# First layer's experts: earlier norms, seven shared batches ahead of the expert tiles, expert rows fetched inside the recurrence

## What was changed

The first attention's barrier goes. The norms of batches 0 to 6 are put between the steps of the last attention turn, the gate logits are formed batch by batch, and the shared expert's batch 0 and part of batch 1 stand between the instructions that choose the experts. Shared batches 2 to 6 follow ahead of the tiles, and only batch 7 comes behind them. Behind the tiles GpSimd fetches the expert rows of batches 0 and 1 before the recurrence, those of 2 and 3 while its first batch is prepared, and those of 4 to 7 one fetch in each step of turns 0 and 1. VectorE adds batch 0 before the barrier and batches 1 to 7 inside the recurrence. The constant `pick` is still loaded behind the barrier, but its conversion is no longer ahead of the recurrence's first batch. Buffers that now live longer got places of their own; the later barriers are renumbered.

```diff
-    sp.wait_ge(s_phase, 8)
-    sp.dma_start(*WEIGHTS1[0]).then_inc(s_weights1, 16)
+    sp.wait_ge(s_phase, 4)
+    sp.dma_start(*WEIGHTS1[0]).then_inc(s_pick, 16)
...
-    phase_end(pool, 0)
-
-
+    for b in range(B):
+        rsqrt(b, rstd, s_bvar, s_brstd)
+
+    pool.wait_ge(s_o, B)
...
-    for b in range(B):
-        rsqrt(b, rstd, s_bvar, s_brstd)
...
+    pool.nop().then_inc(s_phase, 1)
+
+    def gather_back(b, q, k):
+        if q == 0 and k == 0 and b >= 4:
+            pool.wait_ge(s_added, b - 3)
+        pool.indirect_dma_start(
+            out=back[:, b % 4, q, k, :], out_offset=None, in_=e_slots,
+            in_offset=bass.IndirectOffsetOnAxis(ap=row_id[:, k, b * TQ + q:b * TQ + q + 1], axis=0),
+            bounds_check=XT * P - 1, oob_is_err=False).then_inc(s_fetched[b], 16)
+
+    def gather_batch(b):
+        for q in range(TQ):
+            for k in range(TOPK):
+                gather_back(b, q, k)
+
     for par in range(2):
         pool.wait_ge(s_estore[par], 16 * (XG // 2 + par))
-    for b in range(B):
-        if b >= 4:
-            pool.wait_ge(s_added, b - 3)
-        for q in range(TQ):
-            for k in range(TOPK):
-                pool.indirect_dma_start(
-                    out=back[:, b % 4, q, k, :], out_offset=None, in_=e_slots,
-                    in_offset=bass.IndirectOffsetOnAxis(ap=row_id[:, k, b * TQ + q:b * TQ + q + 1], axis=0),
-                    bounds_check=XT * P - 1, oob_is_err=False).then_inc(s_back[b % 4], 16)
-    phase_end(pool, 1)
+    gather_batch(0)
+    gather_batch(1)
+    pool.wait_ge(s_phase, 4)
...
-    def turn(b, bg, par):
+    def turn(b, bg, par, backs=()):
         for e in range(DK):
+            if backs:
+                gather_back(backs[e // 8], (e % 8) // TOPK, e % TOPK)
...
     token_rstd(0)
     token_shift(0)
-    turn(0, None, 0)
-    with pool.Fori(0, B // 2 - 1) as i:
+    gather_batch(2)
+    gather_batch(3)
+    turn(0, None, 0, (4, 5))
+    turn(1, 0, 1, (6, 7))
+    turn(2, 1, 0)
+    with pool.Fori(1, B // 2 - 1) as i:
         turn(2 * i + 1, 2 * i, 1)
         turn(2 * i + 2, 2 * i + 1, 0)
...
+    phase_end(pool, 1)
     phase_end(pool, 2)
-    phase_end(pool, 3)
...
-    turn(B - 1, None, 1)
-    phase_end(act_e, 0)
...
+    last_turn(B - 1)
+    for b in range(B - 1):
+        turned_out(b, TURN_BANK[b])
...
+    silu(0, 0)
+    turned_out(B - 1, TURN_BANK[B - 1])
+    silu(0, 1)
+    silu(0, 2)
...
+    for n in range(3, SHT):
+        silu(0, n)
+    with act_e.Fori(1, B - 1) as b:
+        for n in range(SHT):
+            silu(b, n)
...
-    shared(0, B // 2)
-    act_e.wait_ge(s_actv, SHT * B // 2)
+    act_e.wait_ge(s_actv, SHT * (B - 1))
...
     act_e.wait_ge(s_eact, XT)
-    shared(B // 2, B)
-    phase_end(act_e, 1)
...
+    def last_turn(b):
+        statistics(0)
+        statistics(1)
+        normalise_b(0)
+        statistics(2)
+        normalise_b(1)
+        normalise_b(2)
+        reciprocals(b, 0)
+        statistics(3)
+        divide(b, 0)
+        normalise_b(3)
+        statistics(4)
+        normalise_b(4)
+        reciprocals(b, 1)
+        statistics(5)
+        divide(b, 1)
+        normalise_b(5)
+        statistics(6)
+        normalise_b(6)
+        add_output(b)
+
+    last_turn(B - 1)
+    statistics(B - 1)
...
+    def gate_up(b, n):
+        dve.wait_ge(s_silu, SHT * b + n + 1)
+        v.tensor_tensor(act[:, n, :], gated[:, n % 2, :], bank[:, 3 + 2 * (n % 2), :],
+                        ALU.mult).then_inc(s_actv, 1)
+
+    def add_shared(b):
+        dve.wait_ge(s_ye, b + 1)
+        hb = h[:, ds(b * TQ, TQ), :].rearrange("p q d -> p (q d)")
+        dve.nop().then_inc(s_apart, 1)
+        ch.link(v.tensor_tensor(hb, bank[:, 6, :], hb, ALU.add))
+        dve.nop().then_inc(s_yec, 1)
...
+    gate_up(0, 0)
+    gate_up(0, 1)
...
+    gate_up(0, 2)
...
     for k in range(TOPK):
+        gate_up(0, 3 + k)
         ch.link(v.tensor_reduce(top[:, :], from_left, AX, ALU.max))
         ch.link(v.tensor_tensor(as_high[:, :, :], from_left, top[:, :, None].broadcast_to(wide),
...
+    gate_up(0, 5)
     dve.wait_ge(s_total, 1)
     dve.wait_ge(s_setup, 7)
+    dve.wait_ge(s_routing, 16 * len(ROUTING))
...
+    add_shared(0)
+    gate_up(1, 0)
...
+    gate_up(1, 1)
...
     ch.link(last)
-    def shared(b, i=None, half=0):
+    for n in range(2, SHT):
+        gate_up(1, n)
+    add_shared(1)
+    with dve.Fori(2, B - 1) as b:
+        ch.enter(b - 2, 1)
         for n in range(SHT):
-            dve.wait_ge(s_silu, SHT * b + n + 1)
-            v.tensor_tensor(act[:, n, :], gated[:, n % 2, :], bank[:, 3 + 2 * (n % 2), :],
-                            ALU.mult).then_inc(s_actv, 1)
-        if i is not None:
-            for n in range(2 * half, 2 * half + 2):
-                combine(4 * i + n, i, n)
-        dve.wait_ge(s_ye, b + 1)
-        hb = h[:, ds(b * TQ, TQ), :].rearrange("p q d -> p (q d)")
-        dve.nop().then_inc(s_apart, 1)
-        ch.step(v.tensor_tensor(hb, bank[:, 6, :], hb, ALU.add))
-        ch.wait()
-        dve.nop().then_inc(s_yec, 1)
+            gate_up(b, n)
+        add_shared(b)
+    ch.leave(B - 3)
...
     rows_out(XT // 8, -1)
-    base1 = start1 + B // 2
-    def combine(b, i, n):
-        dve.wait_ge(s_back[n], 16 * TQ * TOPK * (i + 1))
-        dve.nop().then_inc(s_apart, 1)
+    for n in range(SHT):
+        gate_up(B - 1, n)
+    add_shared(B - 1)
+
+    def combine(b):
+        dve.wait_ge(s_fetched[b], 16 * TQ * (1 + TOPK))
         for k in range(TOPK):
             for q in range(TQ):
-                last = v.scalar_tensor_tensor(row(h, b * TQ + q), back[:, n, q, k, :],
-                                              weight[:, k, ds(b * TQ + q, 1)], row(h, b * TQ + q),
-                                              ALU.mult, ALU.add)
-            ch.link(last, apart=s_apart)
+                j = b * TQ + q
+                last = v.scalar_tensor_tensor(h[:, j, :], back[:, b % 4, q, k, :], weight[:, k, j:j + 1],
+                                              h[:, j, :], ALU.mult, ALU.add)
+            ch.link(last)
         dve.nop().then_inc(s_added, 1)
-    with dve.Fori(0, B // 4) as i:
-        ch.base, ch.n = base1 + 10 * i, 0
-        for half in range(2):
-            shared(B // 2 + 2 * i + half, i, half)
-    ch.base, ch.n = base1 + 10 * (B // 4), 0
-    phase_end(dve, 1)
-
-
-    dve.wait_ge(s_weights1, 16 * len(WEIGHTS1))
+    combine(0)
+    phase_end(dve, 0)
+
+
...
+    def pick_in():
+        dve.wait_ge(s_pick, 16)
+        v.tensor_copy(pick[:, :, :].rearrange("p e n -> p (e n)"), pick_f).then_inc(s_picked, 1)
+
+    def turn(b, bx, bg, par, extra={}):
         for e in range(DK):
                 FINISH[e](bg, 1 - par)
             if bx is not None and e in READY:
                 READY[e](bx, 1 - par)
+            if e in extra:
+                extra[e]()
...
-    turn(None, 0, None, 1)
+    turn(None, 0, None, 1, {2: pick_in, 8: lambda: combine(1), 10: lambda: combine(2), 14: lambda: combine(3)})
     turn(0, 1, None, 0)
-    with dve.Fori(0, B // 2 - 1) as i:
-        ch.enter(i, 2 * (3 + 2 + 2))
+    turn(1, 2, 0, 1, {2: lambda: combine(4), 5: lambda: combine(5)})
+    turn(2, 3, 1, 0, {2: lambda: combine(6), 5: lambda: combine(7)})
+    with dve.Fori(1, B // 2 - 1) as i:
+        ch.enter(i - 1, 2 * (3 + 2 + 2))
         turn(2 * i + 1, 2 * i + 2, 2 * i, 1)
...
-    turn(B - 1, None, 1)
-    phase_end(te, 0)
-
-
-    te.wait_ge(s_weights0, 16 * len(WEIGHTS0))
-    te.wait_ge(s_routing, 16 * len(ROUTING))
-    for b in range(B):
+
+    def turn_norm(b):
         te.wait_ge(s_by, b + 1)
-        if b >= 2:
+        if b >= 6:
             te.wait_ge(s_bytc, b - 1)
         for q in range(TQ):
-            last = te.transpose(bank[:, 2 + b % 2, q * P:(q + 1) * P], y_all[:, b * TQ + q, :], ident[:, :])
+            last = te.transpose(bank[:, TURN_BANK[b], q * P:(q + 1) * P], y_all[:, b * TQ + q, :], ident[:, :])
         last.then_inc(s_byt, 1)
-    te.wait_ge(s_bytc, B)
-    for j in range(NT):
-        last = mm(bank[:, 1, j * NE:(j + 1) * NE], yT_all[:, j * P:(j + 1) * P], gate_w[:, :],
-                  start=True, stop=True)
-    last.then_inc(s_logit, 1)
-
...
+
+    def gate_logits(b):
+        te.wait_ge(s_bytc, b + 1)
+        for j in range(b * TQ, (b + 1) * TQ):
+            last = mm(bank[:, 0, 256 + j * NE:256 + (j + 1) * NE], yT_all[:, j * P:(j + 1) * P], gate_w[:, :],
+                      start=True, stop=True)
+        return last
+
+    def last_turn(b, par):
+        for u in range(3, NU2):
+            if u >= EARLY:
+                scores2(b, par, u)
+            if u == 12:
+                broadcast_recips(b, 0)
+            if u % 2:
+                contexts(b, par, (u - 3) // 2)
+                if u == 11:
+                    sums(b, None, 0)
+            if u == 13:
+                turn_norm(0)
+            if u == 14:
+                turn_norm(1)
+        contexts(b, par, 7)
```

(234 more changed lines are left out.)

17 lines of the change are left out of this document (6 added, 11 removed).

## The computation

```python
h = tok(x)                                     # embedding rows plus a bias
h = h + L0_attn(layernorm(h))                  # softmax attention, 8 heads
h = h + L0_ffn(layernorm(h))                   # the experts
h = h + L1_attn(layernorm(h))                  # the recurrence
h = h + L1_ffn(layernorm(h))                   # experts that choose their tokens

def L0_ffn(x):                                 # 4096 tokens
    scores = softmax(x @ gate_w.T)             # 8 experts
    topk_w, topk_i = top_k(scores, 2)
    comb = zeros.at[token, topk_i].add(topk_w)
    y = sum(comb[:, i:i+1] * swiglu(x, w1[i], w3[i], w2[i]) for i in range(8))   # 384 wide
    return y + swiglu(x, sw1, sw3, sw2)        # the shared expert, 768 wide

def wkv_scan(r, k, v, w, u):                   # run forwards and backwards over each sequence
    def step(state, inp):
        rt, kt, vt, wt = inp
        ot = sigmoid(rt) * (einsum('bhde,bhe->bhd', state, kt) + kt * u * vt.sum(-1))
        return wt[..., None] * state + kt[..., None] * vt[..., None, :], ot
```

## Baseline

| what | number |
|---|---|
| median of 3 runs | 1789.17 us |
| the profiled execution's own time / its span | 1785.29 us / 1783.5 us |
| mean granted TensorE clock | 0.845 of full speed |
| busy: PE, DVE, ACT, POOL | 1334.0, 995.5, 510.9, 743.5 us |
| first attention | to about 495 us |
| norms, logits, choice of experts | about 497 to 553 us |
| shared expert, batches 0 to 3 | about 543 to 623 us |
| expert tiles | about 638 to 807 us |
| fetches, adds, shared expert, batches 4 to 7 | about 808 to 898 us |
| recurrence, first scan | 938.39 us |

### Profiler output for the unedited kernel

How to read it: one execution, slowest core, us unless ns; L and a number is a source line. 1 busy time by engine, 2 the same in 40 slices (tenths; PEclk the granted TensorE clock), 3 DMA queues, 4 the chain that set the end, 5 groups by cost and what they waited for, 6 DMA issues and landing times.

```text
span 1783.5 us, 21734 instructions
## 1 busy us (share of the span) xinstructions
PE 1334.0 (75%) x6106; PEld 834.5 (47%) x6107; DVE 995.5 (56%) x1918; ACT 510.9 (29%) x860; POOL 743.5 (42%) x707
## 2 busy tenths in 40 slices
PE   1668889989856869996837778887787313788886
PEld 1335554444453569993514434444443112466654
DVE  3766676766345213333429999999999358500000
ACT  0033334444311212221134444443442100122221
POOL 6320000000014743336707776776767000267776
PEclk9578888998858989998969999999999555588888
DMA  1600000000000112211110000000000100023232
GB/s 50 233 11 1 0 0 0 0 0 1 1 12 30 52 55 59 57 49 48 50 58 1 1 12 12 0 13 12 12 1 12 27 0 0 15 45 61 50 60 29
DMA packets 59057, 50.37 MB, mean 28 GB/s; under 512 B 7591, under 2 KB 52426, under 8 KB 58748
## 3 DMA queue, kind: packets, MB, share of 16 engines
q1 hardware_dynamic: 42620, 32.40, 5.9%
q0 software_dynamic: 16384, 17.33, 5.0%
HBM read 29.12 MB, written 22.02 MB: 29 GB/s over the span
## 4 chain that ended last, share of the span: by engine, by line
PE 38%; DVE 26%; issue 17%; POOL 12%; DMA 3%; ACT 2%; DVEq 1%; POOLq 1%; SPq 0%; ACTq 0%
PE bank L1682 6%; DVE bwd L1242 5%; PE bank L1557 5%; PE bank L1595 3%; DVE fwd L1240 3%; POOL back L529 3%; PE bank L1702 3%; POOL x_slots L506 3%; PE bank L1949 3%; DVE term L1249 3%; DVE neg_max L990 3%; POOL out L620 2%; PE bank L1544 2%; PE bank L1582 2%; PE bank L1622 1%
## 5 line engine op out<-in xcount | busy, mean ns | idle before, releaser
L552 POOL TENSOR_TENSOR kv<-k,v_all 128x512 f32<-128x512 f32 x128 | 163.6, 1278 | 82.4 <-ACT v_all L741 81.7
L990 DVE TENSOR_REDUCE neg_max<-bank 128x1 f32<-128x512 f32 x256 | 164.5, 685 | 28.0 <-PE bank L1557 28.0
L671 ACT ACTIVATE probs<-bank 128x1024 f32<-128x1024 f32 x128 | 129.7, 1024 | 147.4 <-PE bank L1582 145.8
L1240 DVE TENSOR_TENSOR_SCAN fwd<-bank,kv 128x512 f32<-128x512 f32 x128 | 155.5, 1215 | 22.2 <-POOL kv L552 20.8
L495 POOL MEMSET all_ones<- 128x128 f32 x1 | 0.2, 205 | 392.7 <-DVEq L367 392.7
L565 POOL TENSOR_TENSOR both<-fwd,bwd 128x512 f32<-128x512 f32 x128 | 139.7, 1091 | 52.2 <-DVE bwd L1242 52.0
L1242 DVE TENSOR_TENSOR_SCAN bwd<-bank,kv 128x512 f32<-128x512 f32 x128 | 152.9, 1194 | 0.0
L1774 PE MATMUL bank<-part,pick 128*128 128x512 f32 x256 | 92.0, 441 | 80.6 <-DVE term L1249 80.4
L1557 PE MATMUL bank<-k_rows,q_rows 64*128 64x512 f32 x256 | 123.4, 539 | 25.1 <-DVE neg_max L990 19.6
L1785 PE MATMUL bank<-term,ident 128*128 128x512 f32 x256 | 139.0, 627 | 3.7 <-DVE term L1249 3.7
L1452 DVE TENSOR_SCALAR out_rows<-bank,list_w 128x128 f32<-128x128 f32 x64 | 18.1, 344 | 211.0 <-PE bank L1950 210.8
(11 more groups left out here) (304 smaller groups left out, 2601.1 us busy)
## 6 DMA issues: line engine op xcount, KB each, us to landing
x_slots<-act SPq DMA_DIRECT2D x1, 4608.0 KB, 16.1
x_rows<-x_slots SPq DMA_DIRECT2D x18, 256.0 KB, 2.9
e_slots<-e_rows SPq DMA_DIRECT2D x18, 256.0 KB, 2.4
f<-in_f SPq DMA_DIRECT2D x16, 256.0 KB, 3.2
w<-in_w SPq DMA_DIRECT2D x2, 1536.0 KB, 8.7
y_rows<-picked SPq DMA_DIRECT2D x8, 256.0 KB, 2.3
out<-h SPq DMA_DIRECT2D x8, 256.0 KB, 2.8
sw<-in_sw SPq DMA_DIRECT2D x3, 384.0 KB, 6.5
```

The costliest lines, as they stand in the source:

```text
L552: pool.tensor_tensor(kv[:, e % 2, :], k1[:, par, :], v_all[:, e % 2, :], ALU.mult).then_inc(s_kv, 1)
L671: nc.scalar.activation(probs[:, u % 4, :, :], bank[:, s:s + 2, :], ACT.Exp, scale=SCALE).then_inc(s_exp, 1)
L990: v.tensor_reduce(neg_max[:, m // NQ, qt, h4:h4 + 1], bank[:, 2 + m % 2, :], AX, ALU.max, negate=True).then_inc(s_max, 1)
L1240: v.tensor_tensor_scan(fwd[:, e % 2, 1:T + 1], decay_now, kv[:, e % 2, :], 0.0, ALU.mult, ALU.add)
```

## Timing with the edit

New time over old: 0.9713, so faster.

The changed kernel took 1737.18 us (median of 4 runs, 1736.17 to 1738.29) against 1787.28 us for the kernel before in the same comparison: a ratio of 0.9713, 95% interval 0.9693 to 0.9734. The profiled execution's span is 1734.2 us against 1783.5 us, 49.3 us less.

The account below looks back on a forecast made before the run. Bounds: norms, logits, routing and scatter ahead of the tiles, GpSimd's 64 fetches behind, the shared expert hiding until TensorE binds. Tiles' start 5, first scan -72, recurrence 22 sum to -45: 1744 us, range 1720 to 1766.

Parts of the forecast that it names:

- Three shared batches moved ahead of the tiles: Ahead of the tiles: three more shared batches cost 52 us; moving the shared expert is free until TensorE becomes the bound.
- The tiles' start: Start of the expert tiles on TensorE: about 5 us later than at 638, with TensorE and no longer the scatter as bound.
- the norms and logits: Ahead of the tiles: about 16 us gained from norms and logits that start under the last attention turn.
- The batch work inside the routing: Ahead of the tiles: about 15 us of shared expert work placed inside the routing's waits.
- Between tiles and first scan: From the tiles' end to the recurrence's first scan: 72 us gained, the scan near 866 counted from the old tile end.
- What the recurrence gives back: Recurrence turns 0 and 1: GpSimd becomes the bound; 22 us lost, 17 for fetches and 5 for VectorE's adds.
- 17 us down for the fetches: Turns 0 and 1: 32 fetches, 43 us on GpSimd, lose between 12 and 43 us; 17 taken.
- 5 us, without a working, for VectorE's adds: Recurrence turns 0 and 1: 5 us more lost for VectorE's adds.
- Their price of 1.34 us each: GpSimd's fetches behind the tiles: one takes 1.34 us, from 85.5 us for 64.
- The rival that would have ended slower: In the recurrence: VectorE's scans stretch fetches to about 4 us, costing 98 us, ending near 1825; slower given chance 0.03.

## Review

### Why the prediction was right, and which terms of it were mis-sized

**The main cause.** The kernel became 50.1 us faster (1787.28 to 1737.18 us) because the 64 indirect fetches, a run of about 83 us on GpSimd between the tiles and the recurrence, no longer hold up the recurrence's beginning: 32 run ahead of or beside the preparation of its first batch, and 32 in its first two turns. With all fetches and adds put back ahead of the recurrence and everything else left as changed, the kernel took 1771.7 us, so that this is worth 34.5 us net. The gross gain is larger: the first scan came at 924.6 us in that kernel and at 856.0 in the changed one. The turns gave 35 us back: the first three took 167.2 us in that kernel and 202.6 us in the changed one.

**Three shared batches moved ahead of the tiles: needed.** The prediction said that moving the shared expert is free only until TensorE becomes the bound, and charged 52 us for three batches ahead of the tiles. TensorE did become the bound there: the first tile began at 634.7 us, directly behind the seventh batch's sum. It would also have been the bound behind the tiles: with batches 4 to 6 put back there the tiles began 13.8 us earlier (at 620.9 us), but four batches of 17.3 us followed them and the kernel took 1775.2 us. The moves are coupled: with the fetches put back 15.8 us of the gain are left, with the batches put back 12.4 us, and the two losses, 34.5 and 38.0 us, must not be added.

**The tiles' start: mis-sized.** The prediction had it 5 us later, from 52 us of batches against 15.8 us of idle time, 16 us of earlier norms and logits and 15 us of batch work inside the routing. It came 3.5 us earlier (634.7 against 638.2 us). The term that was too small is the norms and logits: they end 29.0 us earlier (503.7 against 532.7 us), not 16. Of this the logits themselves are 6.1 us (13.8 us of matmuls before, 7.7 after, at a higher granted clock; the rows are in the last section); the rest is that most norms now run under the last attention turn. The batch work inside the routing gave back less than the 15 us forecast, about 11 by difference, and the choice of experts, with that work between its instructions, took 30.3 us in place of 19.0. This cost nothing here, because the scattered rows were there (loaded from 617.7 us on) before TensorE was free.

**Between tiles and first scan: mis-sized by a tenth.** Forecast were 72 us less, measured 78.9 (82.4 at the scan less 3.5 at the tiles). The first kv came even earlier, 85.6 us before the old one, but the adds of batch 3 now stand between it and its scan (5.1 us in place of 1.9). The prediction had named one add ahead of the preparation and those within the turns, not this one. Most of the extra 6.9 us is the barrier: the last shared batch began on TensorE at 800.5 us, 4 us before the first fetch, and the barrier came at 821.5 us, where the forecast, less the 3.5 us at the tiles, amounts to about 826.5 (866 - 36 - 3.5). A part of the whole term does not hang on the fetches at all, and the prediction counted it: the load of the constant `pick` (4.9 us on the chain before) and a table load (1.3 us) left the path, and with the fetches back in their place the stretch from the last fetch to the first scan was still 37.0 us in place of 46.6.

**What the recurrence gives back: the step that failed.** The prediction took GpSimd for the bound of the two turns that hold fetches, put 17 us down for the fetches and 5 us, without a working, for VectorE's adds, 22 in all; 33.1 us were lost behind the first scan. The fetches were overrated: with the 32 fetches of the turns left out, the first three turns took 10.0 us less. (Their price of 1.34 us each was a little high as well: the 85.5 us that it divides begin with the store of the last expert rows, 2.29 us; fetches followed each other every 1.30 us.) The adds were underrated: 5 us is less than four batches of adds take even at the speed of the idle stage (4 x 2.3 us), so it holds only if about half of that time hides. It did not hide: in turn 0 GpSimd was the bound, as forecast, but in turn 1 VectorE was the busier engine, 63.8 of 73 us against GpSimd's 55.6, and turn 2, without a fetch, took 69.1 us, as against 57.2 with all fetches and adds put ahead of the recurrence. The scan of the next step stands behind the adds on VectorE, and they ran at half speed: the eight adds of a batch took 3.8 to 5.5 us in the turns, 18.9 us for four batches, against 2.3 us in the preparation. The cause is their second input in SBUF, beside GpSimd's `kv` and `both` (its sum of the two directions). With that input read from PSUM, at the same number and shape, they took 2.27 us a batch beside the same two (9.1 us in all), and the first three turns took 13.6 us less. If the two effects add, which no run tests, fetches (10.0) and this wait (13.6) leave about 12 of the 35.4 us that the three turns lost. The adds at full speed (9.1 us) would account for most of it: turn 2, with two batches of fast adds (4.5 us) and no fetch, was still 5.0 us longer than with everything put ahead (62.2 and 57.2 us). That is argued and not shown.

The Trainium skill states the rule that decides here: on the page "SBUF — State Buffer", section "Who interferes with whom", a VectorE instruction with two SBUF inputs contends with a GpSimd instruction that reads SBUF, because its second input comes through the shared read interface. The traces agree: 4.5 us for eight adds beside `kv` and `both`, 2.27 us with one SBUF input beside the same two, and 2.3 us with two SBUF inputs beside fetches alone. The rule gives no price, but it would have named the conflict ahead of the result; the prediction did not ask what the adds' inputs share.

**Why the total came out well all the same.** The forecast sum was 5 - 72 + 22 = -45 us; the trace has -3.5 - 78.9 + 33.1 = -49.3. Two gains were underrated, by 8.5 and 6.9 us, and one loss by 11.1, so that the errors cancelled in part; that the forecast (1744 us) came within 7 us of the measured time is to this extent luck. The rival that would have ended slower, fetches stretched to about 4 us each by VectorE's scans, had no row behind its 4 us and did not occur: a fetch took 1.00 to 1.30 us in the turns, most of them 1.02 or 1.03, as against 1.00 us before, and 14 of the 16 steps of turn 0 took 3.5 to 3.6 us each, where that turn's mean was 3.3 us before.

### What to carry to other kernels

Work that is moved into a busy stage has to be priced by what it shares with that stage and not by its time in an idle one; the operands are the first thing to look at. When two engines hide under a third, shortening the third pays only as far as the next one, so the moves belong together and have to be measured together. A small load behind a barrier can cost its whole time (4.9 us here), and one can look for it in the chain of waits before looking for busy time.

### What the runs showed of the hardware that was not expected

Eight adds of 128x128 f32 (`scalar_tensor_tensor`, both tensors in SBUF) took 2.3 us beside GpSimd's indirect fetches and 3.8 to 5.5 us beside GpSimd's tensor operations; one single add in turn 1 lasted 1.98 us, to 927.99, just past the end of GpSimd's `kv` at 927.83, where an add usually takes 0.35 us. VectorE's and GpSimd's timeline:

```profile
926.01 1.98 DVE L1252 SCALAR_TENSOR_TENSOR h<-back,weight,h 128x128 f32<-128x128 f32 x1
926.55 1.28 POOL L566 TENSOR_TENSOR kv<-k,v_all 128x512 f32<-128x512 f32 x1
```

The scans and `term`, which read one of their inputs from PSUM, show no such stretch: a forward scan took 1.22 us in the changed kernel's turns and 1.21 us before.

TensorE's granted clock (the last but two of the columns) around the gate logits, first in the kernel before, then in the changed one:

```profile
498.00:518.00 20.00, 8.73 (x32) 5.72 (x32) 18.31 (x102) 4.18 (x7) 8.24 (x8) 0.50 0.07 19
518.00:533.00 15.00, 13.98 (x65) 13.73 (x64) 0.30 (x1) 0.60 (x1) 0.00 (x0) 0.50 0.00 0
```

```profile
484.00:491.00 7.00, 6.96 (x63) 6.31 (x56) 4.50 (x20) 3.05 (x6) 1.01 (x1) 1.00 0.01 2
491.00:505.00 14.00, 13.79 (x79) 9.96 (x78) 7.91 (x33) 4.27 (x6) 2.65 (x5) 0.88 0.14 38
```

Before, TensorE was busy for 8.7 of 20 us during the norms, and the clock stood at 0.50, the level of 1.2 GHz, through the norms and through the 13.8 us of logits behind them, though TensorE was then busy nearly all the time. After, TensorE was busy for 7.0 of 7.0 and then 13.8 of 14.0 us, the clock was 1.00 (2.4 GHz) and 0.88 (a mean over both levels), and the logits took 7.7 us in five pieces (1.04 + 0.96 + 2.74 + 1.97 + 0.95).
